# GNN and gated feed-forward kernel: node degrees summed on TensorE instead of gathered by DMA, with two weight loads moved to an earlier stage

## The chip, the cores and the metric

The kernel runs on one core of one Trainium2 chip. The metric is the device time of one launch in microseconds (us). The core has a matrix engine (TensorE, "PE" in the rows; its weight loads are "PEld"), VectorE ("DVE"), ScalarE ("ACT"), GpSimd ("POOL") and SyncE ("SP"), which issues nearly all transfers. Each engine runs its own instructions in order and waits on semaphores for the others.

## The reference

1250 nodes with 512 features, 20000 directed edges (src to dst, sorted by dst). All in float32.

```
xn    = layernorm(x)
neigh = segment_sum(xn[src], dst) / max(deg, 1)      # deg = edges that end in a node
h     = leaky_relu(xn @ W_self + neigh @ W_neigh + b, 0.01)
x     = x + h / max(norm(h), 1e-12)
g, u, d = ternary(w_gate), ternary(w_up), ternary(w_down)   # per 128 inputs: round(w/scale) in -1..1, times scale
x     = x + (silu(layernorm(x) @ g.T) * (layernorm(x) @ u.T)) @ d.T        # 1408 hidden units
```

## The kernel before

Nodes are tiled as 10 tiles of 125. The neighbour sum is done as a matrix product with a dense count matrix: `a_t[p, s, d]` is the number of edges from node `125*s + p` to node `d`, in float32. It is built on the chip from the edge list.

**First stage (the slots).** A loop of 80 slots, eight per node tile, is written out by hand on every engine. In each slot TensorE (L1273 to L1317) does a quarter of the product of one tile of normalized `x` with `W_neigh` (first four slots of a tile) or `W_self` (last four), line L1306. In the fifth slot it also transposes the next tile (L1247). Then it does about two "chunks" (L1258): a chunk is 128 edges, and the product of two one-hot matrices, `hot_src` and `hot_dst`, adds them to a block of up to 50 columns of the count matrix in PSUM. There are 157 chunks in 32 blocks. VectorE makes the one-hot matrices (L1089, L1098) one slot ahead in its own order, into 7 buffers for `hot_dst` (`HOT`), so it can be at most 7 chunks ahead of TensorE. ScalarE copies every finished block from PSUM to `a_t` (L840), and VectorE adds the one column that a block shares with the block in front of it (`join`, L1055). Layer norm, copies of the products, and the low part `y_lo` of each product are spread over fixed slots too.

**Quantizing the weights.** The three weight matrices come in 34 loads of 3 or 4 pieces of 128x128 (132 pieces, "jobs") into 4 buffers. Each job is an Abs with a sum on ScalarE (L789), a threshold for the whole load on GpSimd (L679), and a compare and multiply on VectorE (L999, the "ternary" step). The first `LOADS1` = 23 loads (92 jobs) belong to the first stage: `jobs_in` gives how many jobs a slot has, 1.6 a slot on average early and late, 1.2 between. The remaining 11 loads go to the second stage, two a turn (`down_jobs`, L358).

**Degrees.** `hot_src` has 126 columns, the last of which GpSimd fills with ones (L656). So partition 125 of `a_t` holds, for each source tile `s`, how many edges each column got: ten rows whose sum is the degree. SyncE copies these ten rows of partition 125 by DMA into `deg_part`, ten partitions (`degrees_out`, L575), in three parts of 3, 3 and 4 node tiles; in its order these copies stand ahead of weight loads 13, 21 and 27. TensorE then contracts the ten partitions with ones, one matmul for each node tile, to get degrees as columns in bank 7 (`degree_columns`, L534, called after the chunks of slots 44 and 65 and in turn 1 of the second stage). VectorE takes their reciprocals (L1122, L1124).

**Second stage (the neighbour sum).** Ten turns, one for each node tile. TensorE does 20 matmuls of 512 columns with `a_t` and the high and low parts of the product, from turn 3 on also the four transposes of the tile of three turns before, line L1343 and L1247. VectorE's turn begins with L1133 (scale the sum by the inverse degree, add the other product) and goes on with the leak, the norm, the residual, statistics and the turn's ternary jobs. GpSimd adds the bias to all ten tiles at the beginning (L719), before it goes on with thresholds. TensorE's turn n waits for VectorE's L1133 of turn n-2.

**Third stage (feed-forward).** 33 units of gate, up and down products in float32r, L1409, with VectorE, ScalarE and GpSimd taking the results.

The function `degree_row` (L525, ten matmuls of a two-column ones matrix with `a_t`, into two rows of bank 7) is there in the kernel before, but is only used on a path for edge lists that don't fit the windows, which this input doesn't take.

Of the kernel before, what the change touches and what calls it, by code (L numbers as in the profile page):

```python
# [26 lines left out]
F32 = mybir.dt.float32  # L27
# [8 lines left out]
WIN = 50  # L36
# [7 lines left out]
def gnn_ffn(nc, x, src, dst, w_self, w_neigh, bias, w_gate, w_up, w_down, out):  # L44
# [23 lines left out]
    DEG_SLOT = [44, 65]  # L68
    DEG_LOAD = [13, 21]
# [82 lines left out]
    a_t = place("a_t", [TQ, NT, N], F32R, "a")  # L152
# [52 lines left out]
    deg_part = small("deg_part", [NT, DEG_COL], F32)  # L205
    deg_row = deg_part[0:2, :]
# [3 lines left out]
    with ExitStack() as ctx:  # L210
# [124 lines left out]

        deg_row_out = sem("deg_row_out")
# [21 lines left out]
        def down_jobs(n):  # L358

            lo, hi = (LOADS1 + max(0, min(NL, 2 * i)) for i in (n, n + 1))  # L360
# [118 lines left out]
        def general_dve(dve, any_outside):  # L479

            with dve.If(any_outside):
# [3 lines left out]
                nc.vector.memset(src_gen[:, TP:TQ], 1.0)  # L485
                dve.drain()
                dve.sem_inc(gen_out, 1)
                with dve.Fori(0, GK) as k:
# [27 lines left out]
                    for s in range(NT):  # L516
                        last = nc.vector.tensor_scalar(a_t[:, s, bass.ds(k * GB, GB)], bank[7][0:TQ, s * GB:(s + 1) * GB],
# [7 lines left out]
        def degree_row(c):  # L525
# [3 lines left out]
            for s in range(NT):  # L529
                last = nc.tensor.matmul(bank[7][0:2, 0:n], ones_r[0:TP, :], a_t[0:TP, s, a * TP:a * TP + n],  # L530
# [36 lines left out]
        def _(sp):  # L567
# [867 lines left out]
```

## Time and profile before

| | |
|---|---|
| time, median of 3 runs | 338.97 us (338.79 to 339.44) |
| time of the profiled execution | 338.97 us |
| its span, first to last instruction | 337.2 us |
| busy share of the span | PE 94%, DVE 89%, ACT 70%, POOL 50% |
| first stage (slots) | from about 17 us to 107.4 us |
| second stage (neighbour sum) | 107.4 us to 162.5 us |
| third stage (feed-forward) | from 162.5 us on |

The stages' edges are read from the timeline, from the first and last matmuls of L1306 and L1343. A busy PE is not PE at its peak, since matmuls are pipelined: one begins before the former has ended, so what a matmul costs a full TensorE is the distance from start to start. The same holds in part for VectorE and ScalarE, whose instructions overlap by a few tens of ns.

### The profile page before, as it was taken

How to read it: one execution, taken by the hardware profiler on the slowest of the kernel's cores; microseconds unless marked ns; L12 is line 12 of the kernel's file. 1: busy time of each engine (PE TensorE's matmuls, PEld its weight loads, DVE VectorE, ACT ScalarE, POOL GpSimd, SP SyncE). 2: the span in 40 equal slices, each digit the busy share in tenths (PEclk: the TensorE clock that was granted, in tenths of full speed). 3: DMA queues.
4: the chain of work that ended last, by engine and by line, in shares of the span. 5: the costliest groups of instructions: out<-in, count | busy, mean ns of one | idle time of the engine just before them, and what ended most of it. 6: DMA issues, size and time to landing. Idle time of an engine off the chain costs nothing.

```text
span 337.2 us, 5722 instructions
## 1 busy us (share of the span) xinstructions
PE 317.1 (94%) x1521; PEld 239.6 (71%) x1521; DVE 299.7 (89%) x782; ACT 236.9 (70%) x636; POOL 169.3 (50%) x235
## 2 busy tenths in 40 slices
PE   8999999999999998889879999999999999999991
PEld 3444455454555786668659898998989988899981
DVE  3699999999994399998799999999999999999993
ACT  2188988789882357864778786867878688676750
POOL 6025000010102950100015596989889897899992
PEclk9999999999999999999979999999999999999998
DMA  7992322232320021311001111111110100000305
GB/s 211 285 233 68 91 62 65 65 92 83 84 82 25 4 62 54 90 27 24 9 21 25 27 24 29 24 25 28 24 26 16 23 2 1 2 1 1 118 7 182
DMA packets 23610, 19.62 MB, mean 58 GB/s; under 512 B 15230, under 2 KB 16084, under 8 KB 23576
## 3 DMA queue, kind: packets, MB, share of 16 engines
q1 hardware_dynamic: 23498, 19.16, 21.4%
q8 instruction: 13, 0.21, 0.3%
q14 instruction: 21, 0.17, 0.2%
q10 hardware_dynamic: 78, 0.08, 0.1%
HBM read 13.73 MB, written 2.56 MB: 48 GB/s over the span
## 4 chain that ended last, share of the span: by engine, by line
PE 56%; DVE 25%; issue 6%; POOL 5%; DMA 3%; ACT 2%; SPq 1%; DVEq 0%; ACTq 0%; POOLq 0%
PE bank L1409 44%; DVE hot_dst L1098 4%; PE bank L1306 4%; POOL z L719 4%; DVE tq_gu L999 4%; DVE tq_d L999 3%; PE bank L1343 3%; DMA x_sb<-in_x 3%; DVE hot_src L1089 2%; DVE bn L985 1%; DVE bn L1154 1%; DVE x_sb L1151 1%; PE bank L1258 1%; PE bank L1247 1%; DVE z L1133 1%
## 5 line engine op out<-in xcount | busy, mean ns | idle before, releaser
L1409 PE MATMUL bank<-x_hi,t_gu 128*128 128x376 f32 (+1 forms) x264 | 94.8, 359 | 1.5 <-ACT t_gu L875 0.8
L1409 PE MATMUL bank<-x_lo,t_gu 128*128 128x376 f32 (+1 forms) x264 | 93.5, 354 | 0.0
L1306 PE MATMUL bank<-w_sb,xnT 128*125 128x512 f32 x160 | 82.9, 606 | 0.5 <-ACT z L823 0.3
L1206 DVE SCALAR_TENSOR_TENSOR g_acc<-bank,nscale,g_acc 128x376 f32<-128x376 f32 (+1 forms) x99 | 64.0, 646 | 4.6 <-PE bank L1409 3.2
L1206 DVE SCALAR_TENSOR_TENSOR u_acc<-bank,nscale,u_acc 128x376 f32<-128x376 f32 (+1 forms) x99 | 63.8, 645 | 0.2 <-issue 0.2
L732 POOL TENSOR_TENSOR acc<-acc,d_one 128x376 f32<-128x376 f32 (+1 forms) x58 | 63.6, 1101 | 0.0
L679 POOL TENSOR_SCALAR thr<-absum 128x4 f32<-128x4 f32 (+1 forms) x34 | 9.6, 282 | 98.3 <-ACT mag_early L789 74.6
L742 POOL TENSOR_TENSOR hh<-sg,u_acc 128x376 f32<-128x376 f32 (+1 forms) x32 | 35.2, 1100 | 45.2 <-ACT sg L926 45.1
L1409 PEld LDWEIGHTS bank<-x_hi,t_gu 128*128 128x128 f32 x264 | 50.3, 191 | 6.6 <-issue 1.0
L1409 PEld LDWEIGHTS bank<-x_lo,t_gu 128*128 128x128 f32 x264 | 50.3, 190 | 3.4
L1258 PEld LDWEIGHTS bank<-hot_dst,hot_src 128*126 128x126 bf16 x157 | 20.6, 135 | 40.7 <-DVE hot_dst L1098 25.8
L1409 PE MATMUL bank<-h_hi,t_d 128*128 128x376 f32 (+1 forms) x132 | 47.4, 359 | 0.1
L1409 PE MATMUL bank<-h_lo,t_d 128*128 128x376 f32 (+1 forms) x132 | 46.6, 353 | 0.0
L1343 PE MATMUL bank<-y_hi,a_t 125*125 125x512 f32 x100 | 40.1, 401 | 0.8 <-DVE a_t L1055 0.8
L1206 DVE SCALAR_TENSOR_TENSOR acc<-bank,nscale,acc 128x376 f32<-128x376 f32 (+1 forms) x62 | 39.4, 643 | 0.5 <-POOL acc L732 0.5
L1343 PE MATMUL bank<-y_lo,a_t 125*125 125x512 f32 x100 | 39.4, 394 | 0.0
L751 POOL TENSOR_TENSOR h_lo<-hh,h_hi 128x376 fp32r<-128x376 f32 (+1 forms) x32 | 35.1, 1098 | 3.1 <-ACT h_hi L948 2.5
L905 ACT ACTIVATE d_one<-bank,nscale 128x376 f32<-128x376 f32 (+1 forms) x58 | 34.8, 604 | 1.7 <-PE bank L1409 1.7
L1098 DVE TENSOR_SCALAR hot_dst<-iota_w,key 128x140 bf16<-128x140 uint16 (+4 forms) x150 | 34.5, 271 | 0.9 <-PE bank L1258 0.8
L789 ACT ACTIVATE mag_early<-raw 128x128 f32<-128x128 f32 x92 | 27.5, 304 | 7.7 <-DVE tq_gu L999 6.5
L999 DVE SCALAR_TENSOR_TENSOR tq_gu<-mag_early,thr,raw 128x128 bf16<-128x128 f32 x88 | 28.9, 354 | 2.8 <-POOL thr L679 2.7
L905 ACT ACTIVATE g_acc<-bank,nscale 128x376 f32<-128x376 f32 (+1 forms) x33 | 20.0, 607 | 16.0 <-PE bank L1409 15.2
(140 smaller groups left out, 545.6 us busy)
## 6 DMA issues: line engine op xcount, KB each, us to landing
raw<-in_L_ffn_w_gate SPq DMA_DIRECT2D x11, 256.0 KB, 2.7
raw<-in_L_ffn_w_up SPq DMA_DIRECT2D x11, 256.0 KB, 2.6
out_x<-x_sb SPq DMA_DIRECT2D x10, 224.0 KB
raw<-in_L_ffn_w_down SPq DMA_DIRECT2D x8, 256.0 KB, 2.6
turned<-tq_gu SPq DMA_TRANSPOSE x80, 2.4
w_sb<-in_L_gnn_W_neigh SPq DMA_DIRECT2D x1, 1024.0 KB, 6.1
w_sb<-in_L_gnn_W_self SPq DMA_DIRECT2D x1, 1024.0 KB, 7.6
x_sb<-in_x SPq DMA_DIRECT2D x2, 448.0 KB
```

The lines of the kernel that those rows point to most:

```text
L732: nc.gpsimd.tensor_tensor(to, to, d_one[:, o, slot, 0:width(u)], ALU.add).then_inc(d_added, 1)
L742: nc.gpsimd.tensor_tensor(hh[:, u % 2, 0:w], sg[:, u % 2, 0:w], u_acc[:, u % 2, 0:w], ALU.mult).then_inc(h_done, 1)
L751: nc.gpsimd.tensor_tensor(h_lo[:, u % h_slots, 0:w], hh[:, u % 2, 0:w], h_hi[:, u % h_slots, 0:w].bitcast(F32), ALU.subtract).then_inc(hlo ...
L789: nc.scalar.activation(mag_of(j), raw_of(j), ACT.Abs, accum_out=absum[:, j:j + 1]).then_inc(abs_done, 1)
L905: nc.scalar.activation(to, bank_of(u, what)[:, 0:width(u)], ACT.Copy, scale=nscale[:, j:j + 1]).then_inc(act_took, 1)
L999: nc.vector.scalar_tensor_tensor(out=tq_of(j), in0=mag_of(j), scalar=thr[:, j:j + 1], in1=raw_of(j), op0=ALU.is_gt, op1=ALU.mult).then_inc ...
L1098: nc.vector.tensor_scalar(to, numbers, key[:, c:c + 1], None, ALU.is_equal).then_inc(hot_made, 1)
L1206: nc.vector.scalar_tensor_tensor(out=to, in0=bank_of(u, what)[:, 0:w], scalar=nscale[:, j:j + 1], in1=to, op0=ALU.mult, op1=ALU.add).then_ ...
L1258: nc.tensor.matmul(bank[k % 3][0:TQ, 0:NT * WIN].rearrange("p (s d) -> p s d", d=WIN)[:, :, lo:hi], hot_src[:, c // SB % SBS, c % SB, 0:TQ ...
L1306: last = nc.tensor.matmul(to[0:TP, :], xnT[:, t, k * TP:(k + 1) * TP], w_sb[:, k, half * D:(half + 1) * D], start=k == 0, stop=k == KD - 1)
L1343: last = nc.tensor.matmul(bank[4 + n % 2][0:TP, :], a_t[0:TP, s, n * TP:(n + 1) * TP], y[:, s, :], start=s == 0 and y is y_hi, stop=s == N ...
L1409: last = nc.tensor.matmul(bank_of(u, what)[:, 0:width(u)], w, parts[h], start=h == 0, stop=h == 1)
```

## The change

The column of ones in `hot_src`, partition 125 of `a_t`, and SyncE's three copies are gone. In their place TensorE sums the 125 partitions of `a_t` itself with `degree_row` (ten float32r matmuls, 376 columns for the first two parts and 500 for the third), ScalarE copies the resulting row from bank 7 to SBUF (`degree_out`), and TensorE turns it into columns with `degree_columns`, now with a contraction over one row instead of ten. The rows come after the chunks of slots 36 and 57, ScalarE's copy in its slots 37 and 58, the columns in slots 39 and 60. The third row comes after turn 0 of the second stage, its copy in ScalarE's turn 0, its columns in turn 1 as before.

Beside that, 25 loads (99 jobs) instead of 23 (92) belong to the first stage; from slot 34 of each engine's own count on, `jobs_in` gives 1.8 jobs a slot instead of 1.6. The second stage has 9 loads left, three in every two turns. Its jobs on VectorE in turns 1 to 6 were 7, 7, 8, 7, 8, 3 and are now 4, 7, 4, 7, 4, 7.

```diff
-    DEG_SLOT = [44, 65]
-    DEG_LOAD = [13, 21]
+    DEG_SLOT = [36, 57]
...
-    a_t = place("a_t", [TQ, NT, N], F32R, "a")
+    a_t = place("a_t", [TP, NT, N], F32R, "a")
...
-    deg_part = small("deg_part", [NT, DEG_COL], F32)
-    deg_row = deg_part[0:2, :]
+    deg_row = small("deg_row", [2, DEG_COL], F32)
...
-        LOADS1 = 2 * NF + 1
+        LOADS1 = 2 * NF + 3
...
-                return max(0, min(JOBS1, -(-(8 * n - 2 * max(0, min(n, 34) - 10)) // 5)))
+                return max(0, min(JOBS1, -(-(8 * n - 2 * max(0, min(n, 34) - 10) + max(0, n - 34)) // 5)))
...
-            lo, hi = (LOADS1 + max(0, min(NL, 2 * i)) for i in (n, n + 1))
+            lo, hi = (LOADS1 + max(0, min(NL, 3 * i // 2)) for i in (n, n + 1))
...
-        def degree_columns(c, rows):
+        def degree_columns(c):
...
-                last = nc.tensor.matmul(bank[7][0:TP, DEG_COL + t:DEG_COL + t + 1], deg_part[0:rows, (t - a) * TP:(t - a + 1) * TP],
-                                        ones[0:rows, 0:1], start=True, stop=True, skip_group_check=True)
+                last = nc.tensor.matmul(bank[7][0:TP, DEG_COL + t:DEG_COL + t + 1], deg_row[0:1, (t - a) * TP:(t - a + 1) * TP],
+                                        ones[0:1, 0:1], start=True, stop=True, skip_group_check=True)
...
-            def degrees_out(c):
-
-                a, b = DEG[c]
-                n = (b - a) * TP
-                if c < 2:
-                    sp.wait_ge(block_out, DEG_BLOCKS[c])
-                    sp.wait_ge(joined, DEG_BLOCKS[c] - 1)
-                    if c:
-                        sp.wait_ge(deg_ready, c)
-                else:
-                    sp.wait_ge(rdeg_done, 1)
-                sp.dma_start(deg_part[0:NT, 0:n], a_t[TP:TQ, :, a * TP:a * TP + n].bitcast(F32)).then_inc(deg_row_out, 16)
...
-            nc.gpsimd.memset(hot_src[:, :, :, TP:TQ], 1.0).then_inc(zeroed, 1)
...
+            def degree_out(c):
+                n = (DEG[c][1] - DEG[c][0]) * TP
+                act.wait_ge(deg_rows, c + 1)
+                nc.scalar.activation(deg_row[:, 0:n], bank[7][0:2, 0:n], ACT.Copy).then_inc(deg_row_out, 1)
...
+                    if slot - 1 in DEG_SLOT:
+                        degree_out(DEG_SLOT.index(slot - 1))
...
                 if slot in DEG_SLOT:
                     c = DEG_SLOT.index(slot)
-                    pe.wait_ge(deg_row_out, 16 * (c + 1))
-                    degree_columns(c, NT).then_inc(deg_ready, 1)
+                    pe.wait_ge(block_out, DEG_BLOCKS[c])
+                    pe.wait_ge(joined, DEG_BLOCKS[c] - 1)
+                    degree_row(c).then_inc(deg_rows, 1)
+                if slot - 3 in DEG_SLOT:
+                    c = DEG_SLOT.index(slot - 3)
+                    pe.wait_ge(deg_row_out, c + 1)
+                    degree_columns(c).then_inc(deg_ready, 1)
...
                 last.then_inc(n_ready, 1)
+                if n == 0:
+                    pe.wait_ge(rdeg_done, 1)
+                    degree_row(2).then_inc(deg_rows, 1)
                 if n == 1:
-                    pe.wait_ge(deg_row_out, 48)
-                    degree_columns(2, NT).then_inc(deg_ready, 1)
+                    pe.wait_ge(deg_row_out, 3)
+                    degree_columns(2).then_inc(deg_ready, 1)
```

Matrices of 126 columns or rows in the chunks and block copies become 125, and the waits on `zeroed` ask for 3 instead of 4.

## Rows read from the trace of the kernel before

**Rows 1.** The page's head: the span of the profiled execution.
```profile
span 337.2 us, 5722 instructions
```

**Rows 2.** The page's chain of work that ended last, by engine.
```profile
PE 56%; DVE 25%; issue 6%; POOL 5%; DMA 3%; ACT 2%; SPq 1%; DVEq 0%; ACTq 0%; POOLq 0%
```

**Rows 3.** Windows: start:end, length, each engine's busy time, TensorE's granted clock, DMA share, GB/s.
```profile
53.60:63.80 10.20, 9.43 (x40) 4.68 (x39) 10.13 (x39) 7.76 (x28) 0.85 (x3) 1.00 0.23 61
63.80:89.30 25.50, 25.19 (x106) 13.12 (x107) 24.49 (x103) 23.39 (x90) 3.21 (x8) 1.00 0.32 85
89.30:107.40 18.10, 17.44 (x74) 9.14 (x72) 14.19 (x61) 12.32 (x38) 0.59 (x3) 1.00 0.23 65
162.50:178.00 15.50, 11.53 (x58) 9.56 (x55) 13.99 (x34) 12.51 (x23) 1.99 (x2) 0.89 0.07 16
```

**Rows 4.** TensorE's timeline, slots 43 to 59: start, length, engine, line, operation.
```profile
61.60 1.05 PE L1306 MATMUL bank<-w_sb,xnT 128*125 128x512 f32 x2
62.95 0.31 PE L1258 MATMUL bank<-hot_dst,hot_src 128*126 128x200 bf16 x1 [0.30 <-DVE hot_dst L1098]
...
63.87 1.04 PE L1306 MATMUL bank<-w_sb,xnT 128*125 128x512 f32 x2
...
65.45 0.81 PE L538 MATMUL bank<-ones,deg_part 10*125 10x1 f32 x6
66.19 1.12 PE L1306 MATMUL bank<-w_sb,xnT 128*125 128x512 f32 x2
...
73.68 1.07 PE L1306 MATMUL bank<-w_sb,xnT 128*125 128x512 f32 x2
...
80.61 1.04 PE L1306 MATMUL bank<-w_sb,xnT 128*125 128x512 f32 x2
...
81.99 1.07 PE L1306 MATMUL bank<-w_sb,xnT 128*125 128x512 f32 x2
...
83.57 1.04 PE L1306 MATMUL bank<-w_sb,xnT 128*125 128x512 f32 x2
```

**Rows 5.** VectorE's timeline, the longest wait for a threshold in the slots.
```profile
76.79 0.35 DVE L999 SCALAR_TENSOR_TENSOR tq_gu<-mag_early,thr,raw 128x128 bf16<-128x128 f32 x1 [0.84 <-POOL thr L679]
```

**Rows 6.** The page's groups, ScalarE: busy, mean ns of one | idle before, releaser.
```profile
L789 ACT ACTIVATE mag_early<-raw 128x128 f32<-128x128 f32 x92 | 27.5, 304 | 7.7 <-DVE tq_gu L999 6.5
L905 ACT ACTIVATE g_acc<-bank,nscale 128x376 f32<-128x376 f32 (+1 forms) x33 | 20.0, 607 | 16.0 <-PE bank L1409 15.2
```

**Rows 7.** TensorE's timeline, six float32r matmuls of 376 columns, first and last.
```profile
164.83 0.33 PE L1409 MATMUL bank<-x_hi,t_gu 128*128 128x376 f32 x1
...
165.69 0.34 PE L1409 MATMUL bank<-x_lo,t_gu 128*128 128x376 f32 x1
```

**Rows 8.** The chain in order of time: twenty float32r matmuls of 512 columns.
```profile
152.24 4.68 PE bank L1343 x20
```

**Rows 9.** VectorE's timeline, the start of turns 1, 2, 6, 7 and 9.
```profile
117.07 0.75 DVE L1133 SCALAR_TENSOR_TENSOR z<-bank,rdeg,z 125x512 f32<-125x512 f32 x1 [2.66 <-PE bank L1343]
...
123.70 0.74 DVE L1133 SCALAR_TENSOR_TENSOR z<-bank,rdeg,z 125x512 f32<-125x512 f32 x1
...
147.18 0.75 DVE L1133 SCALAR_TENSOR_TENSOR z<-bank,rdeg,z 125x512 f32<-125x512 f32 x1
...
151.91 0.75 DVE L1133 SCALAR_TENSOR_TENSOR z<-bank,rdeg,z 125x512 f32<-125x512 f32 x1
...
162.55 0.75 DVE L1133 SCALAR_TENSOR_TENSOR z<-bank,rdeg,z 125x512 f32<-125x512 f32 x1 [1.55 <-PE bank L1343]
```

**Rows 10.** VectorE's timeline, turn 1's residual and ternary jobs, and turn 2's.
```profile
118.58 1.78 DVE L1151 SCALAR_TENSOR_TENSOR x_sb<-z,inv,x_sb 125x512 f32<-125x512 f32 x1
...
121.82 1.95 DVE L999 SCALAR_TENSOR_TENSOR tq_d<-mag_late,thr,raw 128x128 bf16<-128x128 f32 x7 [0.52 <-POOL thr L679]
...
127.05 1.92 DVE L999 SCALAR_TENSOR_TENSOR tq_d<-mag_late,thr,raw 128x128 bf16<-128x128 f32 x7
```

**Rows 11.** GpSimd's timeline, the ten bias additions.
```profile
107.58 13.92 POOL L719 TENSOR_TENSOR z<-z,bias_b 125x512 f32<-125x512 f32 x10 [10.65 <-issue]
```

More of the change, by code:

```diff
@@ L516, in general_dve @@
                     for s in range(NT):
-                        last = nc.vector.tensor_scalar(a_t[:, s, bass.ds(k * GB, GB)], bank[7][0:TQ, s * GB:(s + 1) * GB],
+                        last = nc.vector.tensor_scalar(a_t[:, s, bass.ds(k * GB, GB)], bank[7][0:TP, s * GB:(s + 1) * GB],
                                                        1.0, None, ALU.mult)
@@ L549, in general_pe @@
                         pe.wait_ge(gen_hot, k * (GQ * GC) + j + 1)
-                        nc.tensor.matmul(bank[7][0:TQ, 0:NT * GB], src_gen[:, 0:TQ], hot_gen[:, 0:NT * GB],
+                        nc.tensor.matmul(bank[7][0:TP, 0:NT * GB], src_gen[:, 0:TP], hot_gen[:, 0:NT * GB],
                                          start=j == 0, stop=False, skip_group_check=True).then_inc(gen_used, 1)
@@ L554, in general_pe @@
                             pe.wait_ge(gen_hot, (k * GQ + q) * GC + j + 1)
-                            nc.tensor.matmul(bank[7][0:TQ, 0:NT * GB], src_gen[:, 0:TQ], hot_gen[:, 0:NT * GB],
+                            nc.tensor.matmul(bank[7][0:TP, 0:NT * GB], src_gen[:, 0:TP], hot_gen[:, 0:NT * GB],
                                              start=False, stop=False, skip_group_check=True).then_inc(gen_used, 1)
@@ L560, in general_pe @@
                     pe.wait_ge(gen_taken, c + 1)
-                    last = degree_columns(c, 1)
+                    last = degree_columns(c)
                 last.then_inc(gen_sum, 1)
@@ L1257, in add_chunk @@
                         pe.wait_ge(joined, k - 3)
-                nc.tensor.matmul(bank[k % 3][0:TQ, 0:NT * WIN].rearrange("p (s d) -> p s d", d=WIN)[:, :, lo:hi],
-                                 hot_src[:, c // SB % SBS, c % SB, 0:TQ],
+                nc.tensor.matmul(bank[k % 3][0:TP, 0:NT * WIN].rearrange("p (s d) -> p s d", d=WIN)[:, :, lo:hi],
+                                 hot_src[:, c // SB % SBS, c % SB, 0:TP],
                                  hot_dst[:, c % HOT, 0:NT * (hi - lo)].rearrange("p (s d) -> p s d", d=hi - lo),
@@ L1342, in _ @@
                     for y in (y_hi, y_lo):
-                        last = nc.tensor.matmul(bank[4 + n % 2][0:TP, :], a_t[0:TP, s, n * TP:(n + 1) * TP], y[:, s, :],
+                        last = nc.tensor.matmul(bank[4 + n % 2][0:TP, :], a_t[:, s, n * TP:(n + 1) * TP], y[:, s, :],
                                                 start=s == 0 and y is y_hi, stop=s == NT - 1 and y is y_lo)
                 last.then_inc(n_ready, 1)
+                if n == 0:
+                    pe.wait_ge(rdeg_done, 1)
+                    degree_row(2).then_inc(deg_rows, 1)
                 if n == 1:
-                    pe.wait_ge(deg_row_out, 48)
-                    degree_columns(2, NT).then_inc(deg_ready, 1)
+                    pe.wait_ge(deg_row_out, 3)
+                    degree_columns(2).then_inc(deg_ready, 1)
                 if 3 <= n:
```

20 lines of the change are left out of this document (8 added, 12 removed).

## The prediction

> **What bounds the kernel now.** I read the page's head and chain first. The span is 337.2 us [rows 1]; the profiled execution took 338.97 us, so 1.8 us lie around the span, and as 338.97 is also the median of the runs shown, a difference in the span can be added to that median as it stands. The chain that ended last lies 56% on TensorE and 25% on VectorE [rows 2], so both matter, at different times. Then I read windows, cut where the change touches the kernel. In the slots from 36 on TensorE is busy 9.43 of 10.20, 25.19 of 25.50 and 17.44 of 18.10 us, and VectorE 10.13, 24.49 and 14.19 [rows 3]: up to 89 us the two are level, after it TensorE alone is full and VectorE has about a fifth free.
>
> Busy time says little about a pipelined TensorE, so I measured its pace from the starts of the slots' products. From 66.19 to 73.68 there are seven slots in 7.49 us, 1.07 us each [rows 4], which is TensorE's own pace, with nothing waited for. Two places are slower. Slot 43 starts at 61.60 and slot 44 at 63.87, 2.27 us instead of 1.07: TensorE waits for VectorE's one-hot matrices there, 1.2 us. Slots 57 to 59 start at 80.61, 81.99 and 83.57: 0.3 and 0.5 us too long, 0.8 in all [rows 4]. So behind slot 36 TensorE has 2.0 us of slack, all of it waits for VectorE. In the second stage a turn of TensorE is 20 matmuls in 4.68 us [rows 8], and with the transposes of the later turns 5.3 us, half of the 10.64 us between VectorE's turns 7 and 9, where TensorE sets the pace [rows 9]. VectorE starts turn 2 at 123.70 and turn 6 at 147.18, 5.87 us a turn [rows 9]: it is the slower one there. In turns 1 and 9 VectorE waits for TensorE (2.66 and 1.55 us) [rows 9].
>
> **The change part by part.**
>
> Degree rows on TensorE. The price of a float32r matmul is the distance of starts: six of 376 columns start between 164.83 and 165.69, 0.172 us each [rows 7], and 20 of 512 columns take 4.68 us, 0.234 each [rows 8]. A row of 376 columns is ten, 1.72 us; the third, of 500 columns, is ten of 0.234 times 500/512, 2.28 us. That the stationary matrix has 2 columns instead of 128 can't make it dearer than these rows; below it I know no bound but the moving columns, which stay. I take 1.7, 1.7 and 2.3, together 5.7 us of a full engine.
>
> The Trainium skill would make it cheaper: "TensorE: Matmul & The Clock Gate", section "Back-to-back issue gap", gives a sustained spacing of about 131 ns for 512 columns and 81 for 128, in between about 113 ns for 376. By that the rows would be some 1.1, 1.1 and 1.3 us, and the forecast some 1.2 us lower in the first stage. Rows of this trace have 234 ns for 512 columns and 172 for 376, and the measurement decides.
>
> Degree columns. Three matmuls (six records) take 0.81 us, and the next product starts 0.74 us after them [rows 4]. They keep their count and their width; only the contraction is over one row, not ten. I take no difference (at most the 0.7 us of a group either way, if the shape mattered wholly). They move from slots 44 and 65 to 39 and 60. They wait for ScalarE's copy, which stands two slots, 2.1 us, ahead of them in ScalarE's order; if ScalarE is later than that, TensorE waits for the rest.
>
> First stage, sum. The first row comes at slot 36, about 55 us. VectorE is full there and doesn't notice, except where it would be over 7 chunks ahead. So the row lets TensorE fall behind, and the 1.2 us wait of slot 43 is filled by it: 1.7 - 1.2 = 0.5 us. The second comes at slot 57, just ahead of 0.8 us of waits: 1.7 - 0.8 = 0.9. That is 1.4 us. But VectorE gets more work: 7 jobs more before slot 74, at 1.92/7 = 0.27 us each [rows 10], 1.9 us, of which 0.8 fall before slot 58, where it has no slack, and 1.1 behind it, where it has 3.9 us free [rows 3]. Half of the 0.8 will turn up as waits of TensorE: 0.4. The sum is +1.8 us at the end of the slots (107.4 becomes 109.2). Ends: +0.4 if the rows are hidden wholly and only those waits show; +4.2 if no wait is filled and VectorE's 0.8 comes on top (3.4 + 0.8).
>
> ScalarE. It gets 7 Abs, 0.30 us each by the row of 304 ns [rows 6] with the accumulator read partly beside it, 2.1 us, and two copies of 375 columns from PSUM. The nearest row is the copy at 0.61 us for a mean of 417 columns [rows 6]; I take 0.5 us each. That is 3.1 us over 50 us. Its busy time of 23.39 of 25.50 us [rows 3] counts Abs and accumulator read both, though they overlap, so there is room, and I cost it at nothing. What it costs if there isn't: an Abs late by x makes the threshold late, and VectorE waits, as it does once already for 0.84 us [rows 5]. More of these waits are the likeliest way to the upper end.
>
> SyncE and GpSimd. SyncE's copies go. The third waited for L1122 at the start of the second stage and held back only load 27, which needs the ternary jobs of turn 1, at 121.82 [rows 10], anyhow: nothing gained. The removed memset is a column of 24 elements a partition, run before the edge lists are there to be used: nothing.
>
> Second stage, sum. The third row stands between TensorE's turns 0 and 1, so turn 1's result comes 2.3 us later: VectorE starts turn 1 at 119.3 (counted as if the stage still began at 107.4). There it waited 2.66 us already, so nothing hides the delay. In VectorE's turn 1, 6.63 us long before, three jobs go (0.8 us), the wait of 0.52 us for the threshold goes [rows 10], since the bias additions have ended by then at 121.5 [rows 11], and the residual, 1.78 us beside those additions [rows 10], shrinks a little: 5.1 us. So turn 2 would start at 124.4 by VectorE; by TensorE it is 107.4 + 3 x 4.68 + 2.3 + 1.0 for the four columns (0.74 for three [rows 4]) = 124.7, and 0.2 us to release. I take 124.9, against 123.70, 1.2 us late. From turn 2 to the start of turn 6 VectorE has 22 jobs instead of 30, 2.1 us less, so turn 6 starts at 147.18 + 1.2 - 2.1 = 146.3; turn 6 itself has 7 jobs instead of 3, so turn 7 starts at 152.0 instead of 151.91. TensorE's matmuls of turn 8 begin 5.06 us after VectorE's turn 6 (152.24 less 147.18 [rows 8, 9]), now at 151.4 instead of 152.24; those of turn 9 hang on turn 7, which is not earlier, and that takes back about half. VectorE's turn 9 starts at about 162.1 instead of 162.55: -0.5 us. Ends: -1.1 if all the jobs saved show; +1.0 if the late turn 2 goes through to the end.
>
> Third stage: the same work; it begins with waits and a stretch at the lower clock, 0.89 granted on average over 15.5 us [rows 3], which hangs on VectorE's last turns and moves with them. I take nothing, and keep 1 us either way in mind.
>
> Sum: +1.8 - 0.5 = +1.3 us. 338.97 + 1.3 = 340.3 us.
>
> **The rivals.**
>
> A. Nothing is filled. TensorE's delay lets VectorE run into its limit of 7 chunks, so VectorE is late too and the waits of slots 43 and 57 to 59 come back; or thresholds come late. For it: VectorE is 97% busy up to 89 us [rows 3] and gets more work just there. Against it: 7 chunks are more than three slots of 1.07 us, and a row is 1.7 us. Price: 3.4 + 0.8 - 0.5, up to 4.2: 342.7 to 343.2.
>
> B. It comes out level. The first stage costs 1.0 (the column groups in slots 39 and 60 also fall ahead of waits), the second gives all its 1.1: 338.9.
>
> C. The other side: faster. One mechanism: in the first stage VectorE, not TensorE, sets the pace up to slot 60, as the chain's 25% [rows 2] suggest, so both rows are hidden (+0.4), and the second stage gives the 4 jobs fewer of turns 2 to 6 (29 for 33), 1.1 us. 338.97 + 0.4 - 1.1 = 338.3. It needs TensorE to catch up 3.4 us before slot 79; the point from which it decides is a slack of TensorE over 2.7 us behind slot 36, and I counted 2.0.
>
> D. The change doesn't do what it says: the DMAs' removal frees something (a port, SyncE). DMA share in the slots is 0.23 to 0.32 [rows 3], and these copies are three of dozens. No time of its own.
>
> **How the numbers follow.** Chances: the forecast (+0.7 to +2.5) 0.45, A (over +2.5) 0.18, B 0.22, C 0.14, D 0.01, whose time would lie with C's. About 0.2%, 0.7 us, can be told from no change. Slower: 0.45 + 0.18 = 0.63; same: 0.22; faster: 0.15. The range leaves out about one in ten on either side: from 338.6, which takes in all of B and a part of C, to 342.4, near the lower end of A.
>
> **What would show it.** Right: in the slots ten matmuls of L530 in 1.7 us each; slot 43 to 44 without a wait; slots end near 109.2; the third row 2.3 us, and turn 9 of VectorE some 53 us behind the start of the second stage, not 55.1. Wrong: slots that end at or before 107.8 (C), or new waits of VectorE for thresholds and slots that end past 110 (A); a second stage as long as before; a third stage whose length differs by more than 0.5 us, or a row whose matmuls start at another distance than 0.17 us.

## The result and the profile after

The kernel after takes 344.15 us (median of 4 runs, 343.66 to 345.22), the kernel before 338.88 us on the same chip: a ratio of 1.0157, 95% interval 1.0130 to 1.0185. It is slower, as forecast, but by 5.3 us where 1.3 were forecast; 340.3 us and its range up to 342.4 missed it. The profiled execution took 343.44 us; its head answers [rows 1]:

```profile
span 341.7 us, 5781 instructions
```

To find the difference I cut each execution at three events that every kernel here has: the first product of slot 36, the first matmul of the second stage (L1343 before, L1336 after), and the start of VectorE's turn 9 (L1133 before, L1121 after). The table has the lengths in us, and the difference to before.

| piece | before | after | forecast |
|---|---|---|---|
| slot 36 to the second stage | 53.83 | 59.53 (+5.70) | +1.8 |
| second stage to VectorE's turn 9 | 55.05 | 55.03 (0.0) | -0.5 |
| turn 9 to the end | 174.65 | 174.36 (-0.3) | 0 |

The profiled execution of after reached slot 36 0.9 us sooner (52.78 for 53.67), which varies from run to run; 5.70 - 0.0 - 0.3 - 0.9 gives the 4.5 us between the spans. So the whole loss lies in the slots.

Two readings of the forecast need setting right first. The products that it calls slots 57 to 59, starting at 80.61, 81.99 and 83.57, are those of slots 58, 59 and 60 when the first product is slot 0, as the tables here count; the second row stands directly ahead of them all the same. And the second stage of before began at 107.50 us, not 107.4.

**The slots.** TensorE's timeline of after, slots 36 to 44, start and length first, answers [rows 4] (this view begins at 54.80, so its first line has seven of the row's ten matmuls):

```profile
54.80 1.37 PE L527 MATMUL bank<-a_t,ones_r 125*2 125x376 f32 x7
56.01 1.02 PE L1294 MATMUL bank<-w_sb,xnT 128*125 128x512 f32 x2
...
59.35 0.81 PE L535 MATMUL bank<-ones,deg_row 1*125 1x1 f32 x6
60.09 1.12 PE L1294 MATMUL bank<-w_sb,xnT 128*125 128x512 f32 x2
...
63.30 1.05 PE L1294 MATMUL bank<-w_sb,xnT 128*125 128x512 f32 x2
64.37 1.04 PE L1294 MATMUL bank<-w_sb,xnT 128*125 128x512 f32 x2
```

Slot 37 starts 3.23 us behind slot 36 (52.78), where before it was 1.51 (53.67 to 55.18): the row costs 1.72 us, the forecast's 1.7. The column group is 0.81 us again. And slot 43 to 44 is 1.07 us, not the 2.27 of [rows 4]: its wait is filled, as forecast. Then come waits that before did not have. All waits of TensorE of over 0.15 us between 73 and 106 us in after, with the idle time and its releaser in brackets:

```profile
73.92 0.44 PE L1246 MATMUL bank<-hot_dst,hot_src 128*125 128x260 bf16 x2 [0.61 <-DVE hot_dst L1086]
81.43 0.49 PE L1246 MATMUL bank<-hot_dst,hot_src 128*125 128x200 bf16 x2 [0.41 <-DVE hot_dst L1086]
95.74 0.52 PE L1246 MATMUL bank<-hot_dst,hot_src 128*125 128x220 bf16 x2 [0.17 <-DVE hot_dst L1086]
96.43 1.12 PE L1294 MATMUL bank<-w_sb,xnT 128*125 128x512 f32 x2 [0.17 <-ACT z L807]
103.90 0.29 PE L1246 MATMUL bank<-hot_dst,hot_src 128*125 128x180 bf16 x1 [0.53 <-DVE hot_dst L1086]
104.68 0.31 PE L1246 MATMUL bank<-hot_dst,hot_src 128*125 128x200 bf16 x1 [0.48 <-DVE hot_dst L1086]
```

The brackets understate them, because a matmul's modelled end hangs over into the idle time; the distances of slots give the whole. In the next table each column is a stretch between products of two slots, each number how much longer it is than before. Stretches without a difference above 0.2 are left out; 37-43, 43-45 and 61-66 hold the moved column groups.

| | 36-37 | 37-43 | 43-45 | 51-52 | 57-58 | 58-61 | 61-66 | 66-69 | 73-74 | 74-76 | sum |
|---|---|---|---|---|---|---|---|---|---|---|---|
| after | 1.72 | 0.87 | -2.04 | 0.89 | 2.44 | 0.06 | -0.72 | 0.86 | 1.44 | 0.29 | 5.70 |
| rows only | 1.72 | 0.87 | -2.03 | 0.60 | 1.72 | -0.03 | -0.72 | -0.06 | 0 | 0 | 2.14 |
| 7 jobs only | 0 | 0 | -0.02 | 0.36 | 0.71 | 0.57 | 0.49 | 0.51 | 1.43 | 0.30 | 4.27 |
| pace only | 0 | 0 | -0.03 | 0.36 | 0.71 | 0.57 | 0.49 | 0.52 | -0.01 | 0 | 2.55 |
| 7 jobs early | 0 | 0.09 | 0.60 | 0.44 | -0.01 | 0.06 | 0 | 0 | 0.59 | 0.29 | 2.00 |
| after mended | 1.71 | 0.87 | -1.22 | 1.07 | 1.73 | -0.03 | -0.72 | -0.06 | 0.49 | 0.29 | 4.27 |

(Differences of 45-51 and 52-57, 0.2 at most, are in the sums. The lower rows are the experiments below; the last two kernels took 0.67 and 0.95 us more between slots 12 and 36 besides.) In after, two rows cost 3.44 us, the filled waits give back 1.2 and 0.85, a column group waits 0.2 for ScalarE's copy, and the new waits take 0.89 + 0.72 + 0.86 + 1.44 + 0.29 = 4.2 us: together 5.8, within 0.1 of the 5.70.

**Where the last wait comes from.** VectorE's timeline of after, around its last jobs of the slots; it answers [rows 5]:

```profile
101.10 0.35 DVE L987 SCALAR_TENSOR_TENSOR tq_d<-mag_early,thr,raw 128x128 bf16<-128x128 f32 x1
103.32 0.35 DVE L987 SCALAR_TENSOR_TENSOR tq_d<-mag_early,thr,raw 128x128 bf16<-128x128 f32 x1 [1.87 <-POOL thr L658]
103.59 0.26 DVE L1086 TENSOR_SCALAR hot_dst<-iota_w,key 128x180 bf16<-128x180 uint16 x1
```

GpSimd computes that threshold at 103.09 for 0.20 us, at once behind the fourth Abs of the load. ScalarE's timeline shows why this one is late:

```profile
99.85 0.31 ACT L768 ACTIVATE mag_early<-raw 128x128 f32<-128x128 f32 x1 [0.63 <-DVE tq_d L987]
...
100.63 0.30 ACT L768 ACTIVATE mag_early<-raw 128x128 f32<-128x128 f32 x1
...
100.92 1.02 ACT L753 ACTIVATE hot_src<-src_lo 128x1000 bf16<-128x1000 f32 x1
101.85 0.58 ACT L804 ACTIVATE y_hi<-bank 125x512 fp32r<-125x512 f32 x1
102.32 0.30 ACT L768 ACTIVATE mag_early<-raw 128x128 f32<-128x128 f32 x1
...
102.61 0.30 ACT L768 ACTIVATE mag_early<-raw 128x128 f32<-128x128 f32 x1
```

The load's four Abs come in three places of ScalarE's order, operations from 100.92 to 102.43 us stand ahead of the last two, and the first waits 0.63 us for VectorE to free a buffer. VectorE wants the threshold at 101.45. Behind its first ternary job stands the next one-hot matrix, which TensorE waits for: the wait passes from ScalarE through GpSimd and VectorE to TensorE. This is read from the timelines; no run changes ScalarE's order, so how much of the 1.87 us the order makes is not tested.

The rows reach ScalarE in another way too:

```profile
57.27 0.58 ACT L824 ACTIVATE a_t<-bank 125x490 f32 x1 [1.80 <-PE bank L1246]
57.75 0.45 ACT L773 ACTIVATE deg_row<-bank 2x375 f32<-2x375 f32 x1
58.11 0.57 ACT L804 ACTIVATE y_hi<-bank 125x512 fp32r<-125x512 f32 x1
```

The chunks behind the row come 1.7 us late, so ScalarE's block copy waits 1.80 us, and the Abs queued behind it wait too. VectorE's waits for thresholds from slot 36 on, in after (us in total, times, longest); in before it is one row of 1.6 us, 2, 0.8:

```profile
DVE tq_d L987 <- POOL thr L658: 1.9, 1, 1.9
DVE tq_gu L987 <- POOL thr L658: 1.4, 3, 0.7
```

**The second stage.** VectorE's timeline of after, starts of turns 0, 1, 2, 6, 7 and 9 (it answers [rows 9]), with turn 1's jobs (they answer [rows 10]):

```profile
117.32 0.75 DVE L1121 SCALAR_TENSOR_TENSOR z<-bank,rdeg,z 125x512 f32<-125x512 f32 x1 [4.17 <-PE bank L1336]
124.15 0.75 DVE L1121 SCALAR_TENSOR_TENSOR z<-bank,rdeg,z 125x512 f32<-125x512 f32 x1 [4.92 <-POOL z L698]
...
127.42 1.11 DVE L987 SCALAR_TENSOR_TENSOR tq_d<-mag_late,thr,raw 128x128 bf16<-128x128 f32 x4
129.93 0.75 DVE L1121 SCALAR_TENSOR_TENSOR z<-bank,rdeg,z 125x512 f32<-125x512 f32 x1 [1.40 <-PE bank L1336]
...
151.32 0.75 DVE L1121 SCALAR_TENSOR_TENSOR z<-bank,rdeg,z 125x512 f32<-125x512 f32 x1
157.11 0.74 DVE L1121 SCALAR_TENSOR_TENSOR z<-bank,rdeg,z 125x512 f32<-125x512 f32 x1
...
167.34 0.75 DVE L1121 SCALAR_TENSOR_TENSOR z<-bank,rdeg,z 125x512 f32<-125x512 f32 x1 [2.12 <-PE bank L1336]
```

Counted from the stage's start at 112.31, turns 2, 6 and 7 begin after 17.6, 39.0 and 44.8 us; the forecast put them, counted from 107.50, at 17.4, 38.8 and 44.5. Turn 9 comes after 55.0, not 54.6. The releaser that turn 1's row names is not what held it: turn 1 needs only the second bias addition, which ended at 114.9, while TensorE's last matmul for it ended at 124.11.

### The profile page after: what moved, and what is told of

Read it like the earlier page. It is cut to its first block, busy times and chain, and to the rows that moved or that the text cites. A ratio compares the mean times of both kernels' runs of the same rounds, so it can differ in the third digit from the quotient of the medians.

```text
span 341.7 us, 5781 instructions
## 1 busy us (share of the span) xinstructions
PE 322.2 (94%) x1551; PEld 241.9 (71%) x1551; DVE 300.1 (88%) x782; ACT 238.7 (70%) x639; POOL 168.1 (49%) x234
## 4 chain that ended last, share of the span: by engine, by line
PE 47%; DVE 13%; issue 4%; POOL 3%; ACT 1%; DVEq 0%; POOLq 0%; ACTq 0%
PE bank L1405 37%; PE bank L1336 6%; DVE tq_d L987 2%; POOL acc L711 2%; DVE bn L1142 2%; DVE x_sb L1139 2%; PE bank L1294 2%; DVE z L1121 1%; DVE z L1127 1%; DVE x_lo L1157 1%; PE bank L527 1%; PE bank L1322 1%; POOL h_lo L730 1%; DVE u_acc L1194 1%; DVE acc L1194 0%
## 5 line engine op out<-in xcount | busy, mean ns | idle before, releaser
L1246 PEld LDWEIGHTS bank<-hot_dst,hot_src 128*125 128x125 bf16 x157 | 20.7, 136 | 42.5 <-DVE hot_dst L1086 28.7
L1336 PE MATMUL bank<-y_hi,a_t 125*125 125x512 f32 x100 | 40.1, 401 | 0.8 <-DVE a_t L1043 0.8
L1336 PE MATMUL bank<-y_lo,a_t 125*125 125x512 f32 x100 | 39.5, 395 | 0.0
L768 ACT ACTIVATE mag_early<-raw 128x128 f32<-128x128 f32 x99 | 29.6, 302 | 8.4 <-DVE tq_gu L987 6.7
```

Source lines behind the costliest of these rows:

```text
L768: nc.scalar.activation(mag_of(j), raw_of(j), ACT.Abs, accum_out=absum[:, j:j + 1]).then_inc(abs_done, 1)
L1246: nc.tensor.matmul(bank[k % 3][0:TP, 0:NT * WIN].rearrange("p (s d) -> p s d", d=WIN)[:, :, lo:hi], hot_src[:, c // SB % SBS, c % SB, 0:TP ...
L1336: last = nc.tensor.matmul(bank[4 + n % 2][0:TP, :], a_t[:, s, n * TP:(n + 1) * TP], y[:, s, :], start=s == 0 and y is y_hi, stop=s == NT - ...
```

## The experiments

Each kernel is given with its difference to the kernel named; ratios are to before on the same chip. The stage lengths in the table are those of each profiled execution, as differences to before, in us. Times of single runs scatter by 1 to 2 us, a stretch of the same work behind slot 28 mostly by 0.1 or less, so the stretches decide where medians can't. Most of the kernels with rows or added jobs differ from each other by less than their intervals.

| kernel | median, us | ratio (95%) | slots from 36 | second stage | third |
|---|---|---|---|---|---|
| rows only | 342.35 | 1.0082 (1.0052 to 1.0112) | +2.14 | +1.41 | -0.2 |
| 7 jobs only | 340.96 | 1.0047 (1.0016 to 1.0077) | +4.27 | -1.71 | +0.8 |
| pace only | 342.1 | 1.0068 (1.0035 to 1.0101) | +2.55 | +0.46 | -0.1 |
| rows, third later | 341.1 | 1.0046 (1.0019 to 1.0074) | +2.15 | 0.0 | -0.1 |
| 7 jobs early | 340.39 | 1.0035 (1.0010 to 1.0060) | +2.00 (+0.67 ahead of 36) | -1.71 | +0.9 |
| fewer | 338.91 | 0.9993 (0.9972 to 1.0014) | -0.92 | +0.65 | 0.0 |
| fewer, spread | 335.92 | 0.9914 (0.9894 to 0.9934) | -0.93 | -1.71 | 0.0 |
| rows moved | 342.75 | 1.0111 (1.0077 to 1.0146) | +2.64 | +1.46 | 0.0 |
| rows, fewer, spread | 339.48 | 0.9997 (0.9975 to 1.0019) | +1.67 | -0.73 | -0.3 |
| spread only | 337.49 | 0.9928 (0.9905 to 0.9951) | 0.0 | -1.91 | +0.2 |
| after mended | 343.07 | 1.0113 (1.0059 to 1.0166) | +4.27 (+0.95 ahead of 36) | -1.09 | -0.1 |

### The two parts alone

Rows only is the kernel after with the old split and pace of the jobs:

```diff
-        LOADS1 = 2 * NF + 3
+        LOADS1 = 2 * NF + 1
-                return max(0, min(JOBS1, -(-(8 * n - 2 * max(0, min(n, 34) - 10) + max(0, n - 34)) // 5)))
+                return max(0, min(JOBS1, -(-(8 * n - 2 * max(0, min(n, 34) - 10)) // 5)))
-            lo, hi = (LOADS1 + max(0, min(NL, 3 * i // 2)) for i in (n, n + 1))
+            lo, hi = (LOADS1 + max(0, min(NL, 2 * i)) for i in (n, n + 1))
```

> The change with its degree rows, ScalarE copies and columns, but with the quantizing of before: 23 loads in the first stage, the old pace, two loads a turn. Theory J (the seven more quantizing jobs make VectorE and the threshold chain late in the slots): without them the slots have only the price of two rows less the filled waits, +1.4 to +1.8 us, and none of the new waits of TensorE of 0.6 to 1.5 us seen in the changed kernel near slots 51, 57, 67 and 73; the second stage is 1.2 to 1.7 us longer, since the third row makes turns 1 and 2 late and VectorE has its old jobs; 341.5 to 342.4 us in all. Rival R (TensorE's delay by the rows makes ScalarE, and by it the thresholds, late, whatever the jobs): the new waits are there, slots +4 us or more, 344 us or more. Rival I (both halves are needed together for the waits): as J here, and no cost in the run with the jobs alone.

7 jobs only is the kernel before with the same three lines the other way.

> The kernel before, degrees by DMA, with the quantizing of the changed kernel: 25 loads in the first stage, 1.8 jobs a slot from slot 34 of the count on, three loads in two turns. Theory J: the new waits are there without the rows, slots +3 to +4.5 us, the second stage 1 to 2 us shorter, 340.4 to 342.5 us. Rival R: no new waits, slots at most +0.5 us, second stage shorter, 337.3 to 338.9 us. Rival I: the same as R here. If the two parts add, the differences of this and of the run with the rows alone sum to 5.3 us.

Pace only is the kernel before with the new `jobs_in` alone: 92 jobs, but 1.8 a slot instead of 1.6 behind 34 of the count.

> The kernel before with 23 loads in the first stage and two a turn, only the pace from slot 34 of the count on raised from 1.6 to 1.8 jobs a slot, so the same 92 jobs end some slots earlier. If the waits come from the pace (each load's Abs, threshold and ternary step are closer together than the lag of three slots between ScalarE and VectorE allows): slots +1.5 to +4 us, 340.5 to 343 us. If they come from the amount of work that VectorE has up to slot 73 (theory J in its plain form: 1.9 us more of it): within 0.7 us of before, 338.5 to 339.6.

The parts nearly add: 2.14 + 4.27 = 6.41 in the slots, and both together 5.70: the rows fill 1.0 us of the waits that the jobs make between slots 58 and 66, and 0.4 comes back at 66-69. In the second stage 1.41 - 1.71 = -0.3, together 0.0. By the medians the parts make 2.9 + 1.5 = 4.4 of the 5.3 us, which is the same within the scatter. The larger part of the loss in the slots is the jobs', which the forecast priced at 0.4. The table of stretches splits it once more: the pace alone, without one job more, makes all the new waits up to slot 69, 2.55 us, and the two loads more add those of slots 73 to 76, 1.7 us. In 7 jobs only, TensorE's timeline has these waits:

```profile
80.49 0.49 PE L1258 MATMUL bank<-hot_dst,hot_src 128*126 128x200 bf16 x2 [0.41 <-DVE hot_dst L1098]
82.16 0.32 PE L1258 MATMUL bank<-hot_dst,hot_src 128*126 128x260 bf16 x1 [0.31 <-DVE hot_dst L1098]
82.92 0.27 PE L1258 MATMUL bank<-hot_dst,hot_src 128*126 128x140 bf16 x1 [0.44 <-DVE hot_dst L1098]
...
102.59 0.29 PE L1258 MATMUL bank<-hot_dst,hot_src 128*126 128x180 bf16 x1 [0.52 <-DVE hot_dst L1098]
103.37 0.31 PE L1258 MATMUL bank<-hot_dst,hot_src 128*126 128x200 bf16 x1 [0.48 <-DVE hot_dst L1098]
```

and VectorE's timeline has this one:

```profile
102.01 0.35 DVE L999 SCALAR_TENSOR_TENSOR tq_d<-mag_early,thr,raw 128x128 bf16<-128x128 f32 x1 [1.86 <-POOL thr L679]
```

The 1.86 us are there without the rows, and each of the four kernels with 25 loads in the slots has this wait (1.7 to 1.9 us); the kernels with 23 have none at that place, and their last wait for a threshold is one of 0.5 to 1.3 us, some slots sooner. So this wait belongs to the added loads.

Why had the pace no room? The forecast took VectorE's 3.9 us free time of the last 18.1 us [rows 3] as a reserve for the jobs there. Windows of the kernel before, cut finer (start:end, length, then the busy time of PE, PEld, DVE, ACT and POOL):

```profile
79.53:85.09 5.56, 5.25 (x24) 2.48 (x21) 5.56 (x23) 5.14 (x21) 0.23 (x2) 1.00 0.32 98
85.09:89.37 4.28, 4.28 (x20) 2.14 (x18) 4.18 (x18) 4.13 (x17) 0.99 (x2) 1.00 0.33 73
89.37:94.88 5.51, 5.51 (x28) 3.23 (x27) 4.79 (x21) 4.66 (x19) 0.39 (x2) 1.00 0.27 83
94.88:100.30 5.42, 5.42 (x25) 2.75 (x22) 5.42 (x23) 4.51 (x15) 0.19 (x1) 1.00 0.33 93
100.30:107.50 7.20, 6.44 (x26) 3.10 (x25) 4.01 (x18) 3.08 (x6) 0.00 (x0) 1.00 0.11 30
```

VectorE is full until 100.3 us, but for 0.7 us in which it waits for a threshold; 3.2 us of the free time lie behind its last job. A job added at slot 57 or 66 finds nothing of it. In VectorE's own order, from its one-hot matrices for slot 36 to those for slot 69, pace only has 54 ternary jobs where before has 50, VectorE is idle for 2.2 us instead of 1.1, and the stretch takes 42.4 us instead of 39.6. Of the 2.8 us the four jobs brought forward are 1.1, at the forecast's 0.27 each, and longer waits for thresholds and for ScalarE's block copies another 1.1; the last 0.6 is not traced.

**Slot 51.** Rows only costs 2.14 us in the slots, above its expectation of 1.4 to 1.8, since it has a new wait at slot 51: 0.60 us, and 0.13 behind it. The two timelines of before show why just this slot is hit. VectorE's one-hot matrices for slot 51, and TensorE's two chunks with them:

```profile
72.94 0.45 DVE L1098 TENSOR_SCALAR hot_dst<-iota_w,key 128x260 bf16<-128x260 uint16 x2
73.51 0.34 PE L1258 MATMUL bank<-hot_dst,hot_src 128*126 128x260 bf16 x2
```

At its shortest in this slot VectorE's lead, from the end of a matrix to the start of its chunk, is 0.23 us; in slots 45 to 50 and 52 to 54 it is never below 0.88. In rows only, VectorE waits three times right behind the first row, 0.95 us in all, where before has no wait:

```profile
58.21 0.45 DVE L1086 TENSOR_SCALAR hot_dst<-iota_w,key 128x180 bf16<-128x180 uint16 x2 [0.29 <-PE bank L1246]
...
59.01 0.18 DVE L1043 TENSOR_TENSOR a_t<-bank,a_t 125x10 f32 x1 [0.35 <-ACT a_t L824]
...
60.60 0.62 DVE L987 SCALAR_TENSOR_TENSOR tq_gu<-mag_early,thr,raw 128x128 bf16<-128x128 f32 x2 [0.31 <-POOL thr L658]
```

The first is its limit of 7 chunks: it waits for a buffer that the late TensorE still reads. The second is for ScalarE's late block copy, the third for a threshold. In slot 50 its lead is 0.51 us instead of 1.23, and in slot 51 TensorE waits. With the new pace one more job stands between slots 43 and 51: the lead in slot 50 is 0.75, and slot 51 waits 0.36. In rows moved, where the first row stands behind slot 44, the lead in slot 51 is 1.85 us, and nothing waits.

### The jobs early

7 jobs only, with a smaller dip of the pace in the middle and no rise behind 34:

```diff
-                return max(0, min(JOBS1, -(-(8 * n - 2 * max(0, min(n, 34) - 10) + max(0, n - 34)) // 5)))
+                return max(0, min(JOBS1, -(-(8 * n - 3 * max(0, min(n, 34) - 10) // 4) // 5)))
```

> The kernel before, degrees by DMA, with 25 loads in the first stage and three in two turns in the second, but the seven more jobs are taken up between slots 19 and 43 of VectorE (1.45 jobs a slot there instead of 1.2), and behind it the old pace of 1.6 is kept. If the waits of the run with the jobs alone come from the late pace (1.8 leaves too little room between Abs, threshold and ternary step): this one is 1.5 us or more faster than that run, slots at most +2.2 us over before, since only VectorE's own 1.9 us is left. If VectorE is full in all these slots and volume alone counts: slots as long as in the run with the jobs alone, +3.5 to +4.5 us. The second stage is 1.7 us shorter in either case.

The same 7 jobs cost 2.67 us (0.67 ahead of slot 36, 2.00 behind it) instead of 4.27. By the forecast's row their volume is 1.9 us, which no place seems to hide; 1.6 us is what the late place cost more. That is read from the stretches; the medians, 0.35% and 0.47% above before, don't tell the two apart. The wait for the last load's threshold is 1.68 us here and still costs 0.9 at slots 73 to 76.

### The third row

> As the run with the rows alone, but the third degree row stands after TensorE's turn 3 instead of turn 0, ScalarE's copy in its turn 3, the columns in turn 4, VectorE's inverse degrees in its turn 5, where TensorE has waits for VectorE. Theory: the row's 2.3 us is then hidden; 1.0 to 1.7 us faster than the run with the rows alone. Rival: TensorE's own length of the stage counts in any place, and the two are equal within 0.4 us.

In rows only the third row is followed by a wait. VectorE's turns 0, 1 and 2:

```profile
114.81 0.75 DVE L1121 SCALAR_TENSOR_TENSOR z<-bank,rdeg,z 125x512 f32<-125x512 f32 x1 [4.19 <-PE bank L1336]
121.64 0.75 DVE L1121 SCALAR_TENSOR_TENSOR z<-bank,rdeg,z 125x512 f32<-125x512 f32 x1 [4.95 <-PE bank L1336]
...
127.42 0.75 DVE L1121 SCALAR_TENSOR_TENSOR z<-bank,rdeg,z 125x512 f32<-125x512 f32 x1 [0.63 <-PE bank L1336]
```

Turn 1 waits 4.95 us, 2.3 more than the 2.66 of [rows 9]. With row, copy, columns and reciprocals three turns later (the edits are `n == 0` to `n == 3`, `n == 1` to `n == 4` and `n == 2` to `n == 5` in the four places), turn 1 starts 4.57 us behind turn 0, as before, and the stage is 1.43 us shorter than in rows only: just as long as before. So the 1.4 us are the third row's place at a point where nothing covers it, and VectorE's jobs cover it in turn 3.

### Fewer jobs, and spread ones

Fewer is the kernel before with 22 loads in the slots (88 jobs) and a lower pace behind 34:

```diff
-        LOADS1 = 2 * NF + 1
+        LOADS1 = 2 * NF
-                return max(0, min(JOBS1, -(-(8 * n - 2 * max(0, min(n, 34) - 10)) // 5)))
+                return max(0, min(JOBS1, -(-(24 * n - 6 * max(0, min(n, 34) - 10) - 2 * max(0, n - 34)) // 15)))
```

> The kernel before with the change's step in the other direction: 22 loads (88 jobs) instead of 23 in the first stage, 1.47 jobs a slot from slot 34 of the count on instead of 1.6, 12 loads at two a turn in the second. Theory J (VectorE's volume and pace behind slot 43 set the slots): the waits of TensorE near slots 43 and 57 to 59 shrink, slots -0.5 to -2.0 us; the second stage gets a turn 6 with two loads and is +0.5 to +1.3 us longer; in all 337.8 to 339.5 us. Rival (TensorE's own work is what counts and the waits come from VectorE's fixed statistics): slots within 0.3 us, in all +0.5 to +1.3 us.

Fewer, spread deals the 12 late loads over turns 1 to 8; spread only is the kernel before with this one line, 11 loads over turns 1 to 7:

```diff
-            lo, hi = (LOADS1 + max(0, min(NL, 2 * i)) for i in (n, n + 1))
+            lo, hi = (LOADS1 + max(0, min(NL, (8 * i + 1) // 5)) for i in (n, n + 1))
```

> As the run with fewer loads in the slots, but the 12 loads of the second stage are spread over VectorE's turns 1 to 8 instead of 1 to 6, so that a part falls into turns 7 to 9, where VectorE waits for TensorE. Theory: slots as there, the second stage 1 to 2 us shorter than there; faster than the kernel before by 1 to 2 us. Rival: the loads of the last turns make the low parts and the first feed-forward weights late, and the third stage gives it back.

> The kernel before with one edit: its 11 late loads go (8i+1)//5 over turns 1 to 7 of the second stage instead of two a turn over 1 to 6. Theory (what the second stage can give is jobs taken out of the turns 2 to 6 that VectorE sets, down to the pace of TensorE): slots 0, second stage 53.3 to 53.9 instead of 55.05, 337.5 us. Rival (the 1.7 us come from having fewer jobs late or a shorter first stage, not from their places): second stage 55.0, 339.0.

With fewer jobs the waits of slots 58 and 59 [rows 4] are gone (0.85 us; the products of slots 58 to 60 start at 80.39, 81.43 and 82.51), so those come from the jobs. The wait of slot 43 stays, but fewer takes no job away ahead of it: 43 have begun by then in both kernels. Jobs early has 48 by then, and slots 43 to 45 are 0.6 us longer, so that wait depends on the jobs too; no run removes it by taking jobs away. Fewer, spread is 3.1 us faster than before where 1 to 2 were expected. Spreading alone gives 1.9 us in the second stage with no job taken out of it. VectorE's turns 1, 6 and 9 of spread only, whose second stage starts at 107.72:

```profile
117.29 0.75 DVE L1133 SCALAR_TENSOR_TENSOR z<-bank,rdeg,z 125x512 f32<-125x512 f32 x1 [2.65 <-PE bank L1343]
...
145.51 0.74 DVE L1133 SCALAR_TENSOR_TENSOR z<-bank,rdeg,z 125x512 f32<-125x512 f32 x1
...
160.86 0.75 DVE L1133 SCALAR_TENSOR_TENSOR z<-bank,rdeg,z 125x512 f32<-125x512 f32 x1 [0.55 <-PE bank L1343]
```

Turn 6 starts 37.8 us into the stage, before 39.7; turn 9's wait for TensorE falls from 1.55 [rows 9] to 0.55 us. Four kernels with different numbers of late jobs (33 in 7 jobs only and 7 jobs early, 40 in spread only, 44 in fewer, spread) take 53.34, 53.34, 53.14 and 53.34 us for the stage: about 53.2 us seems to be what it takes once the jobs are out of VectorE's way, and the jobs that the change moved out for 4.3 us in the slots gave nothing that an order did not give for free. Both spread kernels are faster than before, by 0.9% and 0.7%; their intervals overlap.

### The rows elsewhere, and the change mended

Rows moved is rows only with `DEG_SLOT = [44, 65]`, the slots at which the column groups stood before.

> As the run with the degree rows alone, but the first two rows stand in slots 44 and 65, behind TensorE's waits for VectorE of slot 43 and slots 57 to 59 instead of ahead of them. Theory (a row is 1.7 us of a full TensorE, and only waits that come after it can hide it): the two waits stay, the slots cost +3.4 to +3.8 us over before instead of +2.1, the run is about 1.4 us slower than the rows alone. Rival (the place makes no difference, since VectorE catches up anyhow): equal within 0.4 us.

It came out at +2.64 against +2.14, less of a loss than expected. The wait of slot 43 stays (slots 43 to 44 take 2.28 us), but the first row, by which TensorE is then 1.7 us late, fills 0.7 us of the waits of slots 58 and 59 in its turn, and slot 51 has no wait: TensorE's delay is kept until it meets a wait. Where a row stands matters less than how many waits are behind it.

Rows, fewer, spread combines rows only, the third row later, and fewer, spread.

> The change's way of taking degrees (three rows on TensorE), but 22 loads in the first stage instead of 25, the other 12 spread over turns 1 to 8 of the second stage, and the third row taken in turn 3. Theory (the parts add: rows +2.1 us in the slots with nothing queued behind them, fewer jobs -0.9, spread jobs -1.7 in the second stage, the third row hidden in a turn that VectorE sets): slots +1.2, second stage -1.7, third 0, so 338.4 us or 0.5 less than before, and 2.1 above the same kernel without the rows (335.9). Rival (with fewer jobs VectorE has room, so the rows only fill waits): slots 0 or below, 337.2 or less. Rival (the late third row collides with the spread jobs): second stage -0.5 or worse, 339.5.

It took 339.48 us where 338.4 was expected; the rival of a collision had 339.5. The slots are 2.60 us above fewer, spread, the second stage 0.98: the rows cost 3.6 us against the DMA copies in these faster surroundings, more than the 2.15 that rows, third later costs beside before, whose waits they can fill. The third row is no longer hidden, since the spread jobs leave VectorE less behind: turn 5 now waits.

```profile
141.30 0.75 DVE L1121 SCALAR_TENSOR_TENSOR z<-bank,rdeg,z 125x512 f32<-125x512 f32 x1 [0.92 <-PE bank L1336]
```

After mended is the kernel after with the early pace and the third row three turns later.

> The kernel after, with its 7 more jobs taken earlier in the slots (the pace of the run jobs_early: less of a dip between counts 10 and 34, no rise behind 34) and the third row, its copy, its columns and the reciprocals three turns later. Theory (the forecast failed on the late rise of the pace; rows and the volume of the jobs remain): slots +2.1 (rows) +2.7 (jobs taken early, 0.7 of it ahead of slot 36) = +4.8 us, second stage -1.7, third stage 0 to +0.9; 342.0 to 342.9 us instead of 344.15. Rival (the rows make the thresholds late whatever the pace): slots +5.7 or more, 343 or above. Rival (earlier jobs fill other waits than the rows, so both hide in part): slots +3.5, 340.8.

It is slower than its expectation in the first two stages: 4.27 + 0.95 = 5.22 us in the slots where 4.8 was expected, and -1.09 for -1.7 in the second stage, again with the third row not wholly hidden. The late pace and the late threshold are cured in part (57-58 is the bare row again, 66-69 is level, 73 to 76 is 0.8 for 1.7), but 51-52 grows to 1.07 and 43-45 by 0.8, since the early jobs make waits where the rows had filled them. From slot 36 on VectorE waits 2.1 us for gate and up thresholds here, 0.6 in 7 jobs early: the rows' part in the thresholds remains. Its ratio to before and that of after overlap in their intervals, so the 1.1 us in their medians is not certain; the stretches have 1.07 us less in the second stage and 0.5 in the slots.

## Why the forecast missed

- **The rows' price on TensorE**: right. 1.72 us each in slots 36 and 57 (2.80 for 1.08 us between slots 57 and 58 in rows only), and for the third the next matmul starts 2.25 us behind the row's first (119.31 less 117.06). The other price that was weighed, 1.1 and 1.3 us, is an estimate from the 131 ns for 512 columns and 81 ns for 128 of the Trainium skill, "TensorE: Matmul & The Clock Gate", section "Back-to-back issue gap". This trace does not agree: its rows go by 172 ns a matmul of 376 columns.
- **Filled waits**: right for both places, 1.2 and 0.85 us. Rival A came nearest in time. The old waits did not come back, as it had them, but new ones arose, by the two ways that it names: the limit of 7 chunks held VectorE for 0.3 us behind the first row, and thresholds came late.
- **"VectorE is full there and doesn't notice, except where it would be over 7 chunks ahead"**: failed in part. The exception came and had no price, and two more waits came with it. VectorE lost 0.95 us in the three, which came back as 0.7 at slot 51; so the rows alone cost 2.14 us in the slots where the forecast has 1.4.
- **The columns**: level in busy time, 0.81 us; the second group waits 0.2 us for ScalarE.
- **VectorE's 7 more jobs, "half of the 0.8 will turn up as waits of TensorE: 0.4"**: this term failed. It was 4.27 us by itself and some 3.6 beside the rows (5.70 less 2.14). Three errors are in it. The 1.1 us behind slot 58 were set against 3.9 us of free time, of which 3.2 lie behind the last job and 0.7 is a wait for a threshold. Only the 7 jobs' volume was counted, but the new pace also brings the other jobs forward into a full stretch and makes its waits longer, 2.55 us by pace only. And the last load's threshold comes 1.9 us late, 1.7 us at slots 73 to 76.
- **"I cost it at nothing" for ScalarE**: failed with it. ScalarE's busy share left room on average, yet a threshold needs four Abs that stand in different slots, and a row holds up ScalarE's block copy by 1.80 us. The forecast named late thresholds as the way to the upper end and gave them no price. The upper end of +4.2 for this stage left them out, so the range was too narrow.
- **The second stage**: turns 1 to 7 right within 0.3 us, the end 0.5 us late: it was to be 0.5 us shorter and is as long as before (55.03 for 55.05). The third row and the saved jobs, 1.41 and -1.71 alone, cancel.
- **SyncE and the DMAs** (rival D): nothing seen from them. No run takes the copies away without putting the rows in, so what their removal alone brings is not shown.
- **The third stage**: -0.3, in the margin kept.

## What to carry to other kernels

Before work is moved into an engine's free time, cut the windows until the free time has a place: here 3.2 of 3.9 us lay behind the engine's last job and were no reserve. In a chain of in-order engines, price an added load at its slowest member with all that stands between its parts, and try order before volume: dealing the same late jobs differently gave 1.9 us, moving seven of them away cost 4.3 to gain 1.7.

## What the runs showed of the hardware

In 7 jobs only and 7 jobs early the third stage was 0.8 and 0.9 us longer. The window of 15.5 us from the start of turn 9 on, in 7 jobs only, has a granted clock of 0.82; 7 jobs early has 0.83 there and before 0.89:

```profile
164.35:179.85 15.50, 11.54 (x52) 9.59 (x51) 14.01 (x34) 12.56 (x24) 1.99 (x2) 0.82 0.07 16
```

If the clock is either 1.2 or 2.4 GHz, 0.82 means 5.6 us of the 15.5 at the lower level and 0.89 means 3.4, and 2.2 us more at half speed are worth up to 1.1 us. These two executions took 341.60 and 341.82 us, 0.6 and 1.4 above the medians of their kernels, so the longer stretch may belong to the execution and not to the kernel; that stays open. And the copy of a row of 2 partitions by 375 from PSUM takes ScalarE 0.45 us, where its copies of 125 partitions by 490 take 0.57 to 0.59: 750 elements cost about four fifths of what 61250 do.
